# A decoder layer on one core: the first batch's chain ordered first on VectorE, and nine expert outputs held in SBUF

### Which function is being tuned?

```python
# 1. recurrent attention, 16 heads of 8
h_kk = exp(f) * h_kk + outer(beta * k, k)      # one state per token
h_kv = exp(f) * h_kv + outer(beta * k, v)
o = solve(h_kk + diag(lamb), q) @ h_kv         # 30 steps of conjugate gradients
og = o * sigmoid(x @ gate_w1 @ gate_w2)
x = layernorm(x + rmsnorm(og) * norm_weight @ Wo)
# 2. cross attention over 154 context rows, 16 heads of 8
x = layernorm(x + softmax(q @ k.T / sqrt(8)) @ v @ Wo + bo)
# 3. 16 experts, 128 -> 512 -> 128, the 4 best of each token
logits = -|x - keys|^2 + x @ rw + rb
hidden = gelu(x @ w1[e] + b1[e]); y = hidden @ w2[e] + b2[e]
x = layernorm(x + sum(softmax(top4) * y[top4]))
```

### Which lines change?

On VectorE, batch 1's products and scans are split (`products`, `recurrences`) and moved to other places between the steps of batch 0's chain, and all of batch 1's elimination and substitution comes after batch 0's x2. ScalarE copies nine of the thirteen replicated projections of batch 1 out of PSUM (`rep_copies`). The state transposes of batch 1 (`tr`) move on TensorE from ahead of the score maxima to behind `head_rows`. Scores of batch 0 run three banks ahead instead of two, experts 0 and 1 start with four PSUM banks for h instead of two, and warming matmuls (`keep_warm`) are added at four places. ScalarE copies the outputs of experts 0 to 8 of batch 0 to SBUF (`kept_outputs`), the choice of experts of batch 0 (`choose`, `weigh`) and the sums of these nine outputs (`accumulate_kept`) come after batch 1's solve, and batch 1's chain begins at step 30 of the 64 instead of 21.

```diff
-                 ["k", "q", "ksum", "zb", "zf", "qT", "gh", "qss", "g2"] + [("rep", n) for n in range(7)]
-                 + [("tr", d) for d in range(NK)] + [("rep", n) for n in range(7, NR)])
+                 ["k", "q", "ksum", "zb", "zf", "qT", "gh", "qss", "g2"] + [("rep", n) for n in range(NR)]
+                 + [("tr", d) for d in range(NK)])
+        KEPT = 4
...
         def h_bank(b, n):
-            return n % 2 if b == 0 else (0, 1, 6, 7)[n % 4]
+            if b == 0:
+                return (0, 1, 5, 6)[n] if n < FC else n % 2
+            return (0, 1, 6, 7)[n % 4]
...
-        TAIL = dict(solutions=21, head_outputs=22, head_squares=25, attn_projection=27, x1_rows=29,
-                    x1_transposes=31, cross_queries=32, score_maxima=33, maxima=41, scores=44, head_rows=47,
-                    norm_transposes=48, cross_projection=49, x2_rows=51, x2_transposes=53, logits=54,
-                    weigh=55, gate_transposes=58, bias_rows=59)
+        TAIL = dict(solutions=30, head_outputs=31, head_squares=34, attn_projection=35, x1_rows=37,
+                    x1_transposes=38, cross_queries=39, score_maxima=40, maxima=46, scores=48, head_rows=51,
+                    norm_transposes=52, cross_projection=53, x2_rows=55, x2_transposes=57, logits=58,
+                    weigh=59, gate_transposes=62, bias_rows=63)
+        KEPT_Y = [Pt[:, 1, :], Pt[:, 2, :], Pt[:, 3, :], xT_sb[:, 0, :], xT_sb[:, 1, :],
+                  x_sb[:, 0].rearrange("p t d -> p (t d)"), gateT[:, 0, :], fgt[:], kc[:]]
+        NKEPT = len(KEPT_Y)
-        GATES_0 = 1
+        GATES_0 = 58
... TensorE, scores and down blocks
-                if i < 2:
+                ahead = 3 - b
+                if i < ahead:
                     pe.wait_ge(s["qm_ready"], b + 1)
...
-                    if E * b + u >= 2:
-                        pe.wait_ge(s["acc_done"], r * TB + TB * (E * b + u - 1))
+                    if 2 <= E * b + u < NKEPT + 2:
+                        pe.wait_ge(s["y_sb"], u - 1)
+                    elif E * b + u >= 2:
+                        pe.wait_ge(s["acc_done"], r * TB + TB * (E * b + u - 1 - NKEPT))
... TensorE, batch 0's chain
+            keep_warm(5, 3)
             solutions(0)
             head_outputs(0, range(DH))
+            head_squares(0)
             front(1, ("rep", 3))
-            head_squares(0)
+            attn_projection(0)
             front(1, ("rep", 4))
             front(1, ("rep", 5))
-            attn_projection(0)
-            front(1, ("rep", 6))
+            keep_warm(5, 2)
             x1_transposes(0)
             cross_queries(0)
-            for d in range(NK):
-                front(1, ("tr", d))
             pe.wait_ge(s["ks_ready"], 1)
-            early = {1: ("rep", 7), 5: ("rep", 8)}
+            early = {1: ("rep", 6), 3: ("rep", 7), 5: ("rep", 8), 7: ("rep", 9), 9: ("rep", 10), 11: ("rep", 11),
+                     13: ("rep", 12)}
             for n in range(NQ * TB):
                 score_maxima(0, (n,))
                 if n in early:
                     front(1, early[n])
             maxima_transposes(0)
-            front(1, ("rep", 9))
             keep_warm(5, 2)
             pe.wait_ge(s["v_ready"], 1)
-            early = {1: ("rep", 10), 4: ("rep", 11), 9: ("rep", 12)}
...
             for i in range(20):
                 cross_step(0, i)
-                if i in early:
-                    front(1, early[i])
             head_rows(0)
+            front(1, ("tr", 0))
+            front(1, ("tr", 1))
             norm_transposes(0)
+            front(1, ("tr", 2))
             cross_projection(0)
+            front(1, ("tr", 3))
+            front(1, ("tr", 4))
+            keep_warm(0, 2)
             x2_transposes(0)
+            keep_warm(0, 1)
             logits(0)
... ScalarE
+            def rep_copies(b):
+                act.wait_ge(s["solved"], b)
+                for n in range(KEPT, NR):
+                    if n == KEPT + 5:
+                        act.wait_ge(s["kvec_ready"], b + 1)
+                    act.wait_ge(s["rep_ready"], NR * b + n + 1)
+                    copy(rep_copy(n), PS[:, front_bank(b, ("rep", n)), :], "rep_sb")
...
-            right_sides(1)
             regularised(1)
-            states(1)
+            rep_copies(1)
             maxima(0)
             for i in range(20):
                 exps(0, i)
+            right_sides(1)
+            states(1, range(3))
             norm_columns(0)
+            states(1, range(3, NM))
             layer_rstd(2)
             x2_columns(0)
+            nc.scalar.preload_act_table_set(GELU_SET)
             token_squares(0)
-            top_weights(0)
+            def kept_outputs(u):
+                act.wait_ge(s["y_ready"], u + 1)
+                copy(KEPT_Y[u], PS[:, y_bank(u), :], "y_sb")
... VectorE
+            def accumulate_kept(u):
+                dve.wait_ge(s["y_sb"], u + 1)
+                sums_done(u, direct[0])
+                for t in range(TB):
+                    V.scalar_tensor_tensor(acc[:, 0, t, :], KEPT_Y[u][:, t * P:(t + 1) * P], gates[:, t, u:u + 1],
+                                           acc[:, 0, t, :], ALU.mult, ALU.add).then_inc(s["kept_done"], 1)
...
             outputs(0)
+            unit_keys(1)
+            gated(0)
             key_vectors(1)
-            scan(1, 0)
-            gated(0)
-            scan(1, 1)
-            scan(1, 2)
+            products(0, 1)
             head_normed(0)
-            scan(1, 3)
+            products(2)
             attn_residual(0)
             x1_rows(0)
-            for n in range(4, 7):
-                scan(1, n)
+            recurrences(0)
             cross_queries(0)
+            products(3)
             score_maxima(0, range(NQ * TB))
-            scan(1, 7)
+            recurrences(1)
             maxima(0)
... then the other products and scans between the head sums, head_rows, cross_residual, x2_rows, x2_low
+            keep_logits(0)
+            dve.wait_ge(s["kv_ready"], 2 * DH)
             states_copied(1)
-            eliminate(1, 0, (0, 1))
-            head_sums(0, 2)
...
-            choose(0)
-            weigh(0)
-            tail = {0: [lambda b: eliminate(b, 1), lambda b: start_sums(0)], 4: [lambda b: eliminate(b, 2)],
-                    8: [lambda b: eliminate(b, 3), lambda b: eliminate(b, 4)],
-                    12: [lambda b: eliminate(b, 5), lambda b: eliminate(b, 6), lambda b: eliminate(b, 7)]}
+            for k in range(DH):
+                eliminate(1, k)
+            substitute(1)
+            direct = [0]
+            tail = {TAIL["solutions"]: [outputs], TAIL["head_outputs"] + 1: [gated, lambda b: choose(0)],
+                    TAIL["head_squares"]: [head_normed, lambda b: weigh(0)],
+                    TAIL["attn_projection"]: [attn_residual, lambda b: accumulate_kept(0), lambda b: accumulate_kept(1)],
+                    TAIL["x1_rows"]: [x1_rows, lambda b: accumulate_kept(2)], TAIL["cross_queries"]: [cross_queries], TAIL["maxima"]: [maxima],
...
             for q in range(E * FC):
-                if q % FC == FC - 1:
-                    if q >= FC:
-                        dve.wait_ge(s["acc_done"], TB * (q // FC))
+                if q % FC == FC - 1 and q // FC >= NKEPT:
+                    sums_done(3 if q < TAIL["scores"] else NKEPT, direct[0])
                     accumulate(0, q // FC, gates[:, 0:TB, q // FC])
+                    direct[0] += 1
...
                 if q == TAIL["scores"]:
                     for qd in range(NQ):
                         head_sums(1, qd)
+                        for u in ((3, 4), (5, 6), (7, 8), ())[qd]:
+                            accumulate_kept(u)
```

More of the change, by code:

```diff
@@ L214, in decoder_layer, with rep_copy, score_bank @@
                   ("tr", 2), ("tr", 3), ("rep", 10), ("tr", 4), ("rep", 11), ("rep", 12)],
-                 ["k", "q", "ksum", "zb", "zf", "qT", "gh", "qss", "g2"] + [("rep", n) for n in range(7)]
-                 + [("tr", d) for d in range(NK)] + [("rep", n) for n in range(7, NR)])
+                 ["k", "q", "ksum", "zb", "zf", "qT", "gh", "qss", "g2"] + [("rep", n) for n in range(NR)]
+                 + [("tr", d) for d in range(NK)])
+        KEPT = 4
         FIRST_BANKS = {"k": 4, "q": 6, "ksum": 0, "zb": 1, "zf": 2, "gh": 5, "g2": 5, "qT": 7, "qss": 4}
         def front_bank(b, item):
-            if b:
-                return FRONT[1].index(item) % 4
             if isinstance(item, tuple):
                 kind, n = item
+                if b:
+                    return 1 + n % 3 if kind == "rep" else (2, 3, 1, 2, 3)[n]
                 return (n + 3) % 4 if kind == "rep" else (7, 4)[n % 2]
-            return FIRST_BANKS[item]
+            return FRONT[1].index(item) % 4 if b else FIRST_BANKS[item]
+        def rep_copy(n):
+            if n < KEPT + 5:
+                return M[:].rearrange("p i j g -> p (i j g)")[:, (n - KEPT) * S:(n - KEPT + 1) * S]
```

(151 more changed lines are left out.)

42 lines of the change are left out of this document (20 added, 22 removed).

### What did one profiled run look like?

The page is one execution under the profiler, slowest core; times in us unless marked ns, Lnnn a source line. Parts: engine busy times, 40 slices in busy tenths (PEclk is TensorE's granted clock), DMA queues, the critical chain, the costliest instruction groups (busy, mean ns, idle before and its releaser), DMA issues.

```text
span 431.2 us, 5963 instructions
## 1 busy us (share of the span) xinstructions
PE 355.0 (82%) x1976; PEld 266.0 (62%) x1976; DVE 269.5 (63%) x521; ACT 193.7 (45%) x327; POOL 117.0 (27%) x111
## 2 busy tenths in 40 slices
PE   8996304665788746999689999899999999999994
PEld 4352101221543235899658689549888999999994
DVE  3899999898796856899983777114544122122124
ACT  3663770013406514444318723764856444444442
POOL 5829400003200000445222222202324244344310
PEclk9998855688969975899989999999999999999998
DMA  6000000001100100032202111101131232232220
GB/s 194 8 2 2 0 0 0 0 0 49 51 0 0 49 2 0 1 99 79 70 20 79 49 50 49 51 0 51 56 92 58 91 98 63 83 98 81 66 73 24
DMA packets 17108, 19.80 MB, mean 46 GB/s; under 512 B 6440, under 2 KB 8384, under 8 KB 17088
## 3 DMA queue, kind: packets, MB, share of 16 engines
q1 hardware_dynamic: 17088, 19.55, 14.9%
HBM read 19.01 MB, written 0.52 MB: 45 GB/s over the span
## 4 chain that ended last, share of the span: by engine, by line
PE 61%; DVE 27%; ACT 7%; issue 3%; ACTq 0%; DVEq 0%
PE PS L589 21%; PE PS L577 6%; PE PS L579 6%; PE PS L578 6%; DVE tmp L1042 5%; DVE M L1042 4%; DVE Akk L1042 3%; PE PS L387 3%; DVE nmx L1178 3%; PE PS L466 2%; PE PS L436 2%; PE PS L479 2%; DVE rpiv L1119 2%; PE PS L472 2%; ACT Pt L824 1%
## 5 line engine op out<-in xcount | busy, mean ns | idle before, releaser
L589 PEld LDWEIGHTS PS<-wrep,hid 128*128 128x128 f32 x1024 | 134.2, 192 | 11.7 <-issue 1.1
L855 ACT ACTIVATE hid<-PS,b_sb 128x512 f32<-128x512 f32 x128 | 87.0, 687 | 110.1 <-PE PS L579 109.9
L589 PE MATMUL PS<-wrep,hid 128*128 128x128 f32 x1024 | 135.2, 276 | 0.0
L1012 POOL TENSOR_TENSOR w1H<-wrep,onesq 128x512 fp32r<-128x512 f32 x32 | 42.3, 1321 | 274.5 <-PE PS L579 218.7
L577 PE MATMUL PS<-x2H,w1H 128*128 128x512 f32 x128 | 62.9, 491 | 1.6 <-ACT hid L855 1.5
L1244 DVE SCALAR_TENSOR_TENSOR x<-PS,gslot,x 128x128 f32<-128x128 f32 x56 | 15.8, 344 | 59.7 <-PE PS L589 59.7
L579 PE MATMUL PS<-x2H,w1L 128*128 128x512 f32 x128 | 51.7, 404 | 0.0
L578 PE MATMUL PS<-x2L,w1H 128*128 128x512 f32 x128 | 51.6, 403 | 0.0
L387 PE MATMUL PS<-xT_sb,wrep 128*128 128x512 f32 x52 | 30.1, 691 | 22.4 <-issue 22.4
L1014 POOL TENSOR_TENSOR w1L<-wrep,w1H 128x512 fp32r<-128x512 f32 x32 | 43.4, 1355 | 2.5
L1244 DVE SCALAR_TENSOR_TENSOR x<-PS,gates,x 128x128 f32<-128x128 f32 x68 | 19.1, 345 | 19.8 <-PE PS L589 19.6
(11 more groups left out here) (218 smaller groups left out, 474.4 us busy)
## 6 DMA issues: line engine op xcount, KB each, us to landing
wrep<-in_w1T SPq DMA_DIRECT2D x32, 256.0 KB, 2.8
wrep<-in_w2T SPq DMA_DIRECT2D x32, 256.0 KB, 2.6
xT_sb<-in_xT SPq DMA_DIRECT2D x2, 256.0 KB, 2.7
x_sb<-in_xTok SPq DMA_DIRECT2D x1, 512.0 KB
b_sb<-in_b1T SPq DMA_DIRECT2D x32, 2.0 KB, 2.4
out<-x_sb SPq DMA_DIRECT2D x2, 256.0 KB, 2.7
xw_sb<-in_xw SPq DMA_DIRECT2D x1, 256.0 KB, 4.1
wqkv_sb<-in_wqkv SPq DMA_DIRECT2D x1, 192.0 KB, 2.5
```

Of the source, the lines that this page charges most:

```text
L589: last = mm(PS[:, y_bank(u) if bank is None else bank, t * P:(t + 1) * P], hid[:, u % 2, c, t * P:(t + 1) * P], w2_sb[:, u % 2, c, :], sta ...
L855: A(hid[:, u % 2, c, :], PS[:, h_bank(b, n), :], ACT.Gelu, bias=b1_sb[:, u % 2, c:c + 1]).then_inc(s["gelu_ready"], 1)
L1012: Gp.tensor_tensor(chunks(w1H), chunks(w1_sb), bc(onesq[:], 1, FC), ALU.mult).then_inc(wh_ready[k], 1)
```

### How long did it take before?

| | before |
|---|---|
| median of 3 runs | 432.82 us (432.71 to 435.09) |
| profiled execution | 433.16 us, span 431.2 us |
| busy: TensorE | 355.0 us (82%) |
| busy: VectorE | 269.5 us (63%) |
| busy: ScalarE | 193.7 us (45%) |
| busy: GpSimd | 117.0 us (27%) |
| chain that ended last | PE 61%, DVE 27%, ACT 7%, issue 3% |
| mean granted clock of TensorE | 0.914 |

### Did it help?

The edit saved 5.0% of the run time.

The changed kernel takes 412.62 us (median of four runs, 409.85 to 412.72) against 432.99 us for the kernel before: ratio 0.9504, 95% interval 0.9455 to 0.9554, that is 4.5 to 5.5% less. The profiled execution took 412.63 us.

What follows compares the result with a forecast made beforehand. Bounds: batch 0's dependent chain with VectorE up to about 165 us, then nearly always busy TensorE. Gains of 13 (chain), 3 (experts' start) and 5.7 (solve wait) less 4 (new stalls), about 17.5 us, gave 415.5 us, range 409 to 424.

Steps and rivals of the forecast that it cites:

- the wait for the second solve: TensorE in the expert run, 210 to 220 us: its 5.7 us idle waiting for batch 1's solve would go.
- the chain: Batch 0's dependent chain, with VectorE in it, up to about 165 us: would be about 13 us shorter.
- the start of the experts: Start of the expert run, at half clock with bank and table-load stalls: warming, four banks and early load save about 3 us.
- from the first down block (the first product with w2) to the end: Rest of the expert run: 5.7 us of TensorE idle time would go, against 4 us of new stalls.
- Up to the first score maximum: Batch 0's chain: gate product 3.3 us earlier, scans ahead of head norm and residual 1.9, transposes ahead of maxima 3.6.
- The maxima with seven projections between them: Batch 0's score maxima: seven projections between the maxima tiles in place of two would give 1.5 us back.
- From the transposes of the maxima to the first score: Around batch 0's maxima: one scan less before them and one projection less behind them would save 1.8 us.
- the score steps: Batch 0's scores: three projections of about 1 us leave and the third bank saves 1 us more, 4 us together.
- The second solve needs about 37 us: Batch 1's solve, starting with the experts, would need about 37 us and end before step 30, removing 5.7 us of idle.
- 4 us of new stalls in batch 1's chain: Batch 1's chain: 27 steps of filler instead of 32 and 15 us more VectorE work cost 4 us.
- warming: TensorE's clock at the start of the experts: with four banks and the early table load, about 3 us saved.

### Why was the prediction right?

It forecast 415.5 us (409 to 424), and 412.6 were measured. The direction and both mechanisms hold: the experts start earlier because batch 0's chain no longer waits for batch 1's work, and the wait for the second solve is nearly gone. Several sizes and one reason were off, and they partly cancel, which is luck: the chain gave 18.0 us where 13 were forecast, the start of the experts 4.3 where it was 3, and from the first down block (the first product with w2) to the end 1.9 us were lost where 1.7 were to be gained.

**The main cause.** The first down block of the experts starts at 153.3 us instead of 175.6, 22.2 us earlier; from there to the end the kernel after needs 257.5 us and the kernel before 255.6. No single part makes those 22 us. With VectorE's first four scans put back between the chain's steps the kernel took 418.8 us; with two PSUM banks instead of three for the scores and of four for the first expert, and no early table load, 418.7; with the expert choice back ahead of the second solve and the sums back among its steps 419.2; without the warming matmuls 416.2. That is 6.2, 6.1, 6.6 and 3.6 us. Each is uncertain by some 2 to 3 us, so that their sum of 22.5 beside the measured 20.4 does not say how far the parts overlap. The transposes and projections that moved on TensorE, and ScalarE's copies of the projections, were not put back by themselves.

**"The chain: about 13 us."** Mis-sized: 18.0 us by the first up chunk (167.4 to 149.4). Up to the first score maximum 8.8 us were forecast and 9.8 measured. The maxima with seven projections between them lost 0.5 us, not 1.5: they hide behind VectorE's reductions. From the transposes of the maxima to the first score (4.45 us before, 3.51 after) it was 0.9 against 1.8, and the score steps, up to the last head sum, gave 4.9 us against 4 (21.1 before, 16.2 after). The rest was missed: from the last head sum to the first up chunk (the first product with w1) nothing was forecast, and 2.8 us were gained, mostly because TensorE runs there at full clock. The cross projection takes 1.16 instead of 2.08 us, the x2 transposes 0.66 instead of 1.12. Without the warming matmuls 1.7 of these 2.8 us were lost again, but not those of the cross projection.

**"The start of the experts: 3 us."** 4.3 measured (from first up chunk to first down block, 8.2 before and 3.9 after). Clock, banks and table load belong together here: without the warming the clock was 0.52 and the stage took 6.1 us; with two banks and the late load it took 5.6, and the third chunk waited 1.4 us. Four banks hold only for expert 0's four up chunks; the later experts of batch 0 have two. The forecast left out a fourth part. ScalarE in the kernel before:

```profile
169.29 0.22 ACT L842 ACTIVATE w<-w 128x16 f32<-128x16 f32 x1 [3.64 <-DVE w L1042]
169.53 1.28 ACT L855 ACT_TABLE_LOAD   x1
```

ScalarE waited 3.64 us for VectorE's expert choice, and only then loaded the gelu table and began the first gelu. With the choice back ahead of the solve, and the banks and the warming kept, the stage took 5.9 us: moving the choice carries about as much as either of the others. The table load lasts 1.28 us in the traces. The Trainium skill, page "ScalarE: Activation LUTs", section "Table sets: the hidden batching unit", gives about 2.7 us for a switch of set; its section "What ACT_TABLE_LOAD costs" splits this into 1.28 us for the load and 1.38 us for a drain. This case's traces agree on the load and show no such drain: here the instruction ahead of the load ends 0.02 us before it, and the first gelu starts at 170.82, 0.01 us behind it. So it is 1.28 us that the early load takes out of the chain.

**"The second solve needs about 37 us, and step 30 of the experts' 64 comes later than that."** The 37 us failed, though nearly all of the 5.7 us of waiting did go. Near 37 us is what the first solve takes (38.8 in the trace of the kernel after, 39.3 to 78.2). The second, beside the experts, took from 149.9 to 202.5 us, 52.7 us, and TensorE waited 0.5 us for it. That step 30 lay just late enough for a solve 14 us longer than forecast is luck; there is no margin. VectorE and GpSimd in the kernel after:

```profile
164.94 1.69 POOL L1072 TENSOR_TENSOR w1H<-wrep,onesq 128x512 fp32r<-128x512 f32 x1 [2.46 <-PE PS L610]
165.52 1.93 DVE L1102 TENSOR_TENSOR tmp<-M,Akk 128x768 f32<-128x768 f32 x1
166.71 1.87 POOL L1074 TENSOR_TENSOR w1L<-wrep,w1H 128x512 fp32r<-128x512 f32 x1
167.48 1.92 DVE L1102 TENSOR_TENSOR M<-M,tmp 128x768 f32<-128x768 f32 x1
...
170.61 0.96 DVE L1102 TENSOR_TENSOR tmp<-M,Akk 128x768 f32<-128x768 f32 x1
```

A product of the same size takes 0.96 us when it starts between GpSimd's weight splits (tensor operations that prepare the experts' weights) and 1.93 us when it starts during one, and the splits lengthen too (1.69 and 1.87 against 1.28 elsewhere). The two solves of this trace consist of the same 53 VectorE instructions, shape by shape. The 28 that overlap no split take the same time in both. The 25 that do overlap one hold the whole difference, 13.9 us: 16 of them, all with two inputs in SBUF and all started while a split was running, are longer, 13 of these by 0.96 to 1.14 us whatever their size; the six that had started before the split are not longer, and neither are the three reciprocals, which have one input. So the 14 us arise beside the splits and nowhere else. The Trainium skill, page "SBUF — State Buffer", section "SBUF: two separate sides", says that VectorE and GpSimd share a pair of ports as an exclusive lock, held by whichever instruction starts first, which a VectorE operation with two SBUF inputs needs as well; the trace agrees on which of the two is held up. No run took the splits away.

**"4 us of new stalls in batch 1's chain, from fewer steps and 15 us more of VectorE work."** About 5.5 us of new waits (TensorE's idle time from the first down block to about the end of batch 0's run is 9.4 us before, with the 5.7 us gap in it, and 9.7 after, with 0.5), and at most about 1.6 us of clock (257.5 less 255.6 us, less the 0.3 of idle time). As to the reason, the half with the work is refuted. Five waits make up most of it, at the projection, the x1 transposes, the first and a later score maximum and the first scores, 7.4 us together. Without the 36 late sum instructions they stood as they were, but for 0.3 us at the x1 transposes, where VectorE now waited for ScalarE instead; and with the sums and the expert choice both out of batch 1's chain, but its later steps kept, they came to 7.0 us. This although the chain of waits of the kernel after runs through those sums right ahead of the x1 transposes. What is left as their cause is the new step numbers: fewer steps between the links, and the score maxima in six steps instead of eight. No run put these back alone.

**The clock.** The forecast took warming as a term of its own, part of 3 us. The eight warming matmuls alone, in the kernel before, gave 0.3% (433.8 to 432.2 us), although the clock in 160 to 170 us rose from 0.50 to 0.81. In the changed kernel they are worth 3.6 us. In the kernel before VectorE's scans still set the chain (its x2 came only 0.7 us earlier), and though the first down block came 2.1 us earlier, TensorE waited 5.7 us for the second solve all the same.

### What carries over to other kernels?

When two chains share an in-order engine, put the steps of the one that gates the busy engine first, and let the other's work fill its waits; hold results in SBUF where that frees the engine for a long uninterrupted job. Size a job by its time beside the engines that will run then, not by its time when alone: here 39 us became 53. Price warming, banks and order together, as one's gain may stay hidden behind another's limit (the warming gave 1.6 us alone and 3.6 in the changed kernel), and undo one part at a time to see what it carries.

### What did the runs show of the hardware?

- The same VectorE product of two SBUF operands, 128x768 in float32, takes 0.96 us alone and 1.92 to 1.93 us when it starts during a GpSimd tensor operation; started just before one, it keeps its 0.96 us and the GpSimd operation is the longer one (1.63 and 2.00 instead of 1.28 us).
- The addition is nearly the same for small and large ones: 128x256 went from 0.42 to 1.40 us, 128x1280 from 1.49 to 2.46.
- A table load on ScalarE takes 1.28 us in every trace here.
- The same 16 transposes take 1.97 us at a granted clock of 1.00 and 3.48 us at 0.59. The latter came with one bank less in the score steps and more waiting of TensorE in them; the kernel before, also with two banks, has 1.97.
- The granted clock of one and the same kernel differs between its executions: the kernel after took 409.9 us at a mean clock of 0.959 and 412.6 to 412.7 us at 0.951.
